# Four even chunks, another set of batched rows, and copies moved from ScalarE to VectorE

**Profile.** How to read it: one execution, slowest core, us unless ns; L and a number is a source line. 1 busy time by engine, 2 the same in 40 slices (tenths; PEclk the granted TensorE clock), 3 DMA queues, 4 the chain that set the end, 5 groups by cost and what they waited for, 6 DMA issues and landing times.

```text
span 850.5 us, 34825 instructions
## 1 busy us (share of the span) xinstructions
PE 794.3 (93%) x14212; PEld 321.6 (38%) x14212; DVE 622.9 (73%) x663; ACT 558.1 (66%) x4232; POOL 483.9 (57%) x517
## 2 busy tenths in 40 slices
PE   5788899998999999999899999998999999998988
PEld 3555554333444333333233333333333333332333
DVE  3467676897975668998775558997875568997940
ACT  0148417999911489999811469999911369999931
POOL 6777777777777777777777777777771000000000
PEclk9899999999999999999999999999999999999999
DMA  9511111111111111111111111111110000000000
GB/s 330 202 31 31 31 30 28 30 29 30 30 30 28 28 28 30 28 30 29 29 30 27 28 29 29 29 29 28 30 31 10 2 2 3 3 3 2 3 3 0
DMA packets 21626, 29.42 MB, mean 35 GB/s; under 512 B 11126, under 2 KB 11672, under 8 KB 20955
## 3 DMA queue, kind: packets, MB, share of 16 engines
q0 software_dynamic: 16384, 16.81, 11.0%
q1 hardware_dynamic: 3402, 8.79, 2.8%
q10 hardware_dynamic: 1680, 1.61, 0.6%
HBM read 27.17 MB, written 0.01 MB: 32 GB/s over the span
## 4 chain that ended last, share of the span: by engine, by line
PE 47%; ACT 39%; DVE 8%; issue 4%; DMA 1%; SPq 0%; ACTq 0%; DVEq 0%
ACT batch_prod L436 37%; PE bilinear L572 18%; PE bilinear L640 11%; PE sums L614 10%; PE bilinear L586 4%; DVE prod L491 4%; DVE batch_prod L502 3%; PE bilinear L549 3%; ACT emb_t L395 1%; PE sums L598 1%; DVE w_comb_sb L472 1%; DMA b_sb<-b_top 1%; ACT sums_sb L406 1%; DVE prod L488 1%; PE bilinear L517 0%
## 5 line engine op out<-in xcount | busy, mean ns | idle before, releaser
L491 DVE TENSOR_TENSOR prod<-bilinear,emb_t 128x1024 f32<-128x1024 f32 (+2 forms) x440 | 426.9, 1004 | 110.6 <-PE bilinear L572 106.9
L436 ACT ACTIVATE batch_prod<-batch_prod 128x64 f32<-128x64 f32 x2048 | 488.9, 240 | 27.0 <-DVE batch_prod L502 27.0
L357 POOL DMA_INDIRECT emb<-table,ids_sb x384 | 362.4, 944 | 117.0 <-issue 115.8
L572 PE MATMUL bilinear<-emb_t,k_sb 64*32 64x512 f32 (+2 forms) x7680 | 404.7, 512 | 16.9 <-ACT emb_t L395 6.0
L436 ACT ACTIVATION_READ_ACCUMULATOR batch_prod<-batch_prod 128x1 f32 x2048 | 381.5, 186 | 0.0
L572 PEld LDWEIGHTS bilinear<-emb_t,k_sb 64*32 64x32 f32 x7680 | 140.1, 108 | 225.5 <-issue 147.4
L614 PE MATMUL sums<-prod,row_sel 64*32 64x512 f32 (+2 forms) x3680 | 212.6, 511 | 11.9 <-ACT sums_sb L406 11.0
L502 DVE TENSOR_TENSOR batch_prod<-bilinear,emb_first 128x1024 f32<-128x1024 f32 x128 | 155.7, 1216 | 62.8 <-PE bilinear L586 61.9
L357 POOL DMA_INDIRECT emb_first<-table,ids_sb x128 | 120.9, 945 | 42.0 <-issue 38.6
L586 PE MATMUL bilinear<-k_sb,emb_t 64*32 64x512 f32 x2048 | 139.7, 593 | 2.0 <-ACT emb_t L395 1.4
L395 ACT ACTIVATE emb_t<-bilinear 128x512 f32<-128x512 f32 (+2 forms) x80 | 40.0, 503 | 143.4 <-PE bilinear L549 133.8
(11 more groups left out here) (25 smaller groups left out, 95.7 us busy)
## 6 DMA issues: line engine op xcount, KB each, us to landing
emb<-table,ids_sb POOLq DMA_INDIRECT x384
k_sb<-k_slots SPq DMA_DIRECT2D x2, 1088.0 KB, 17.4
emb_first<-table,ids_sb POOLq DMA_INDIRECT x128
k_sb<-k_slots SPq DMA_DIRECT2D x1, 1600.0 KB
k_sb<-k_slots SPq DMA_DIRECT2D x1, 1472.0 KB, 14.8
k_sb<-k_slots SPq DMA_DIRECT2D x1, 960.0 KB, 9.4
k_sb<-k_slots SPq DMA_DIRECT2D x1, 896.0 KB
k_sb<-k_slots SPq DMA_DIRECT2D x1, 576.0 KB, 10.7
```

The lines of the kernel that those rows point to most:

```text
L357: nc.gpsimd.indirect_dma_start(fields_of(i, j, t)[:, f % 2, :], None, tables[f], bass.IndirectOffsetOnAxis(ap=ids_sb[:, start + t, f:f + 1 ...
L436: last = nc.scalar.activation(products, products, ACT.Copy, accum_out=batch_sums[:, t, half, row + f:row + f + 1])
L491: last = nc.vector.tensor_tensor(prod[:, at:at + 2, 0:n], bilinear[:, bank:bank + 2, 0:n], emb_t[:, j:j + 1, 0:n].to_broadcast([P, 2, n]), ...
L572: last = nc.tensor.matmul(bilinear[col:col + QUARTER, bank + row // EMB, 0:n], k_sb[row:row + EMB, operand, col:col + QUARTER], emb_t[row: ...
```

**Old kernel.**

| | before |
| --- | --- |
| time, median of 3 runs (lowest to highest) | 852.25 us (851.25 to 852.27) |
| profiled execution: time, span | 852.44 us, 850.5 us |
| TensorE (PE) busy | 794.3 us, 93% |
| VectorE (DVE) busy | 622.9 us, 73% |
| ScalarE (ACT) busy | 558.1 us, 66% |
| GpSimd (POOL) busy | 483.9 us, 57% |
| chain that ended last | PE 47%, ACT 39%, DVE 8%, issue 4% |

**Task.**

```python
rows, cols = np.triu_indices(32, k=1)            # 496 pairs
p, q = e[:, rows, :], e[:, cols, :]              # e: (2048, 32, 64), gathered
pij = jnp.einsum('bpe,dpe,bpd->bp', p, kernel, q)
z = pij @ W.T + b                                # 496 -> 256
h = jnp.concatenate([z, dense_ctx], axis=1)
h = jnp.maximum(h @ W_top1 + b_top1, 0.0)        # 272 -> 512
h = jnp.maximum(h @ W_top2 + b_top2, 0.0)        # 512 -> 256
y = h @ W_top3                                   # 256 -> 1
```

**Patch.** The chunks become four of 512 rows. The batched doubles are 4 to 11 in place of 8 to 15. Batches, turns and layers get new places in the order of work. The copies of the sums and the outputs of the layers go from ScalarE to VectorE; ScalarE keeps the copies of turns and the reduces.

```diff
--- before.py
+++ after.py
@@ -17,7 +17,7 @@
 DOUBLES = NUM_FIELDS // 2
 
 
-CHUNK_TILES = (1, 3, 4, 4, 4)
+CHUNK_TILES = (4, 4, 4, 4)
 CHUNKS = [(sum(CHUNK_TILES[:i]), tiles) for i, tiles in enumerate(CHUNK_TILES)]
 NCHUNKS = len(CHUNKS)
 assert sum(CHUNK_TILES) * P == BATCH
@@ -26,8 +26,8 @@
 
 BATCHED_FIELDS = 8
 BATCHED_DOUBLES = BATCHED_FIELDS // 2
-FIRST_BATCHED = 8
-BATCHED = BATCHED_FIELDS * 2 * (DOUBLES - FIRST_BATCHED)
+BATCHED_ROWS_OF = range(4, 12)
+BATCHED = BATCHED_FIELDS * 2 * len(BATCHED_ROWS_OF)
 
 
 
@@ -41,7 +41,7 @@
 
 
 
-SLOTS = [(m, j) for m, j in OPERANDS if m < FIRST_BATCHED or j is None or j >= BATCHED_DOUBLES]
+SLOTS = [(m, j) for m, j in OPERANDS if m not in BATCHED_ROWS_OF or j is None or j >= BATCHED_DOUBLES]
 NSLOTS = len(SLOTS)
 
 
@@ -63,13 +63,18 @@
 PROD_BLOCKS = 12
 PROD_QUADS = PROD_BLOCKS // 4
 BATCH_PRODS = 3
-TURNS_AHEAD = 4
-TURN_EVERY = 4
-FIRST_LAYER = 8
+TURNED_BEFORE = 2
+FIRST_LAYER = 10
 LAYER_EVERY = 4
-FIRST_BATCH_AFTER = 20
-LAST_BATCH_BEFORE = 10
 REDUCE_LAG = 2
+
+
+TURNS_EARLY = {83: 0, 85: 1, 87: 2, 89: 3, 91: 4, 93: 5}
+TURNS = {1: 6, 4: 7, 8: 8, 12: 9, 16: 10, 20: 11, 24: 12, 28: 13, 32: 14, 36: 15}
+
+
+BATCH_FROM, BATCH_EVERY = 4, 2.5
+FIRST_BATCH_FROM, FIRST_BATCHES, THEN_FROM, THEN_EVERY = 8, 8, 16, 2.8
 
 
 
@@ -121,7 +126,7 @@
 
 def batched_row(m, c):
 
-    half, n = divmod(((m - FIRST_BATCHED) * 2 + c) * BATCHED_FIELDS, 4 * BATCHED_ROWS)
+    half, n = divmod(((m - BATCHED_ROWS_OF[0]) * 2 + c) * BATCHED_FIELDS, 4 * BATCHED_ROWS)
     return half, n // BATCHED_ROWS * 32 + BATCHED_AT + n % BATCHED_ROWS
 
 
@@ -131,7 +136,7 @@
         quad = n // 4
         for half, pair in enumerate(block_pairs(n)):
             rows[(quad // GROUP_QUADS * HALVES + half) * P + n % 4 * 32 + quad % GROUP_QUADS] = pair_index(*pair)
-    for m in range(FIRST_BATCHED, DOUBLES):
+    for m in BATCHED_ROWS_OF:
         for c in range(2):
             half, row = batched_row(m, c)
             for r in range(BATCHED_FIELDS):
@@ -142,15 +147,19 @@
 def units(i):
 
     tiles = CHUNKS[i][1]
-    batches = [(m, t) for m in range(FIRST_BATCHED, DOUBLES) for t in range(tiles)]
-    after = SLOTS.index((FIRST_BATCHED, BATCHED_DOUBLES)) if i == 0 else FIRST_BATCH_AFTER
+    batches = [(m, t) for m in BATCHED_ROWS_OF for t in range(tiles)]
+    if i > 0:
+        after = [BATCH_FROM + n * BATCH_EVERY for n in range(len(batches))]
+    else:
+        after = [FIRST_BATCH_FROM + n if n < FIRST_BATCHES else THEN_FROM + (n - FIRST_BATCHES) * THEN_EVERY
+                 for n in range(len(batches))]
     order, done = [], 0
     for s in range(NSLOTS):
         order.append(("slot", i, s))
-        while done < len(batches) and after + done * (NSLOTS - LAST_BATCH_BEFORE - after) / len(batches) <= s:
+        while done < len(batches) and after[done] <= s:
             order.append(("batch", i, batches[done]))
             done += 1
-    order += [("batch", i, b) for b in batches[done:]]
+    assert done == len(batches)
     return order
 
 
@@ -172,29 +181,28 @@
 def program():
 
     steps = [("fold", 0, 0)]
-    steps += [("turn", 0, j) for j in range(TURNS_AHEAD)]
+    turned = 0
     sums, reduces = [], []
     for at, (kind, i, which) in enumerate(ALL_UNITS):
+        if i == 0:
+            needed = max(row_of(unit) for unit in ALL_UNITS[at:at + TURNED_BEFORE] if unit[1] == 0)
+            steps += [("turn", 0, j) for j in range(turned, needed + 1)]
+            turned = max(turned, needed + 1)
         steps.append((kind, i, which))
         if kind == "slot":
             quads = [q for q in range(NQUADS) if last_slot_of_quad(q) == which]
             sums += [(at + SUM_LAG, ("sum", i, q)) for q in quads]
             if which == NSLOTS - 1:
                 sums.append((at + SUM_LAG + 1, ("join", i, 0)))
-            if i > 0 and which % TURN_EVERY == TURN_EVERY - 1 and TURNS_AHEAD + which // TURN_EVERY < DOUBLES:
-                steps.append(("turn", i, TURNS_AHEAD + which // TURN_EVERY))
-            turn = (which - NSLOTS) // TURN_EVERY + TURNS_AHEAD
-            if i + 1 < NCHUNKS and which % TURN_EVERY == TURN_EVERY - 1 and turn >= 0:
-                steps.append(("turn", i + 1, turn))
+            if i > 0 and which in TURNS:
+                steps.append(("turn", i, TURNS[which]))
+            if i + 1 < NCHUNKS and which in TURNS_EARLY:
+                steps.append(("turn", i + 1, TURNS_EARLY[which]))
             k = (which - FIRST_LAYER) // LAYER_EVERY
-            if i > 0 and which % LAYER_EVERY == LAYER_EVERY - 1 and 0 <= k < NOUTS:
+            if i > 0 and (which - FIRST_LAYER) % LAYER_EVERY == 0 and 0 <= k < NOUTS:
                 steps.append(("layer", i - 1, k))
         else:
             reduces += [(at + REDUCE_LAG * (half + 1), ("reduce", i, (*which, half))) for half in range(HALVES)]
-        if i == 0:
-            ahead = ALL_UNITS[at + 1:at + 4]
-            steps += [("turn", 0, row_of(u)) for u in ahead[-1:] if u[1] == 0 and row_of(u) >= TURNS_AHEAD
-                      and FIRST_OF_ROW[0][row_of(u)] == u]
         while reduces and reduces[0][0] <= at:
             steps.append(reduces.pop(0)[1])
         while sums and sums[0][0] <= at:
@@ -390,38 +398,10 @@
                 if i > 0:
 
                     act.wait_ge(s_prod, (i - 1) * NSLOTS + LAST_SLOT[j] + 1)
-                    if j >= FIRST_BATCHED:
+                    if j in BATCHED_ROWS_OF:
                         act.wait_ge(s_batch_prod, BATCH_USE[i - 1, (j, CHUNKS[i - 1][1] - 1)] + 1)
                 nc.scalar.activation(emb_t[:, j, 0:cols(i)], bilinear[:, ring_bank("turn", i, j), 0:cols(i)],
                                      ACT.Copy).then_inc(s_emb_t, 1)
-
-            def group_out(i, g):
-                if g < NGROUPS - 1:
-                    act.wait_ge(s_summed, i * NQUADS + GROUP_QUADS * (g + 1))
-                else:
-                    act.wait_ge(s_joined, i + 1)
-
-                wait(act, s_layer, i * NOUTS)
-                for half in range(HALVES):
-                    nc.scalar.activation(sums_sb[:, g * HALVES + half, 0:cols(i)], sums[:, half, 0:cols(i)],
-                                         ACT.Copy).then_inc(s_sums_out, 1)
-
-            def layer_out(i, k):
-                n = cols(i)
-                source = bilinear[:, ring_bank("layer", i, k), 0:n]
-                act.wait_ge(s_layer, i * NOUTS + k + 1)
-                if k == 0:
-
-                    wait(act, s_stored, i * 16)
-                if k < H1_OUTS:
-                    nc.scalar.activation(h1_sb[:, k, 0:n], source, ACT.Relu,
-                                         bias=b_comb_sb[:, k:k + 1]).then_inc(s_layer_out, 1)
-                elif k < H2_OUTS:
-                    m = k - H1_OUTS
-                    nc.scalar.activation(h2_sb[:, m, 0:n], source, ACT.Relu,
-                                         bias=b2_sb[:, m:m + 1]).then_inc(s_layer_out, 1)
-                else:
-                    nc.scalar.activation(y_sb[:, 0:n], source[0:1, :], ACT.Copy).then_inc(s_layer_out, 1)
 
             def reduce(i, m, t, c):
 
@@ -441,14 +421,8 @@
             for kind, i, which in PROGRAM:
                 if kind == "turn":
                     turn_out(i, which)
-                elif kind == "sum" and (which + 1) % GROUP_QUADS == 0:
-                    group_out(i, which // GROUP_QUADS)
-                elif kind == "join":
-                    group_out(i, NGROUPS - 1)
                 elif kind == "reduce":
                     reduce(i, *which)
-                elif kind == "layer":
-                    layer_out(i, which)
 
         @block.vector
         def _(dve):
@@ -502,11 +476,45 @@
                 nc.vector.tensor_tensor(batch_prod[:, use % BATCH_PRODS, :, :], bilinear[:, bank:bank + 2, :],
                                         first.to_broadcast([P, 2, COLS]), ALU.mult).then_inc(s_batch_prod, 1)
 
+            def group_out(i, g):
+                if g < NGROUPS - 1:
+                    dve.wait_ge(s_summed, i * NQUADS + GROUP_QUADS * (g + 1))
+                else:
+                    dve.wait_ge(s_joined, i + 1)
+
+                wait(dve, s_layer, i * NOUTS)
+                for half in range(HALVES):
+                    nc.vector.tensor_copy(sums_sb[:, g * HALVES + half, 0:cols(i)],
+                                          sums[:, half, 0:cols(i)]).then_inc(s_sums_out, 1)
+
+            def layer_out(i, k):
+                n = cols(i)
+                source = bilinear[:, ring_bank("layer", i, k), 0:n]
+                dve.wait_ge(s_layer, i * NOUTS + k + 1)
+                if k == 0:
+
+                    wait(dve, s_stored, i * 16)
+                if k < H1_OUTS:
+                    nc.vector.tensor_scalar(h1_sb[:, k, 0:n], source, b_comb_sb[:, k:k + 1], 0.0, ALU.add,
+                                            ALU.max).then_inc(s_layer_out, 1)
+                elif k < H2_OUTS:
+                    m = k - H1_OUTS
```

(11 more changed lines are left out.)

**Effect.** New time over old: 1.0036, so close to no change.

The changed kernel takes 854.99 us (median of 13 runs, 854.18 to 856.55); the kernel before takes 851.76 us beside it (13 runs, 849.62 to 854.36). The ratio is 1.0036, 95% interval 1.0025 to 1.0047: slower by 0.36%, some 3 us. The forecast was 835 us. The profiled execution took 855.48 us, with a span of 853.6 us.

The account below looks back on a forecast made before the run. The prediction took TensorE to bound the kernel, held back by ScalarE's chain in the batched stretch and by short chunks. From 852 us it took 13 for three full chunks and 5 for the first: 834, predicted as 835, range 825 to 847.

Parts of the forecast that it names:

- the end of the first chunk: Join of the first 512 rows: placed near 232 us, against about 238 us before, counted as 5 us saved.
- the last gather: First chunk: the last of its 128 gathers was expected near 155 us.
- the wait before row 12: Early first chunk: TensorE was expected to wait some 15 us for gathers.
- The gathers: First chunk: 128 gathers needed, priced at 1.22 us each from 41 in 50 us.
- ScalarE's queue: Batched work: ScalarE needs 3.8 to 3.9 us per batch against TensorE's 4.1, so ScalarE stops being the chain.
- the later chunks: Full chunks: 32 batches over 80 slots instead of 66 save 4 to 5 us each, 13 us in three.
- The same 512 rows before: Kernel before the change: these rows were taken to end at about 238 us.
- the copies on VectorE: Per chunk: eleven copies of about 0.6 us, some 7 us in 190; VectorE was expected to keep up.
- The other side: Whole kernel: the strongest opposing case, 860 us by three ways; chance of slower 0.08.
- a starved first chunk: First chunk, opposing case: starved, it ends near 250 us; part of the 860 us case, chance of slower 0.08.
- turns of the second chunk: Second chunk, opposing case: its turns wait for their gathers; part of the 860 us case, chance of slower 0.08.
- the ring of three double banks: Batched stretch, opposing case: VectorE, over 90% busy, stalls this ring; part of 860 us, chance of slower 0.08.

**Why the forecast of 835 us was wrong.**

**The main cause of the outcome** is that the first 512 rows are done at 259.1 us, 12.2 us later than before, which outweighs the 10.6 us that the last two stretches between joins win. (The join is the last step of a chunk on TensorE before its layers.) What makes them late is the new order of work and set of batched rows: with only these put into the kernel before, its chunks and copies kept, the first 512 rows were done at 261.4 us. Within that order the greatest part found is where the first eight batches stand. One follows each of slots 8 to 15, and a batch costs ScalarE 3.8 us of reduces. ScalarE was nearly idle (1.79 us busy at 43 to 75 us) and then busy from 89 to 120 us, and TensorE stood still for the copies of turned embeddings queued among and behind the reduces (3.41 and 2.05 us). With the same work and only these eight batches moved up into the wait for gathers, the kernel took 845.6 us, 1.06% less than the kernel before, and the 512 rows were done at 249.5 us, 9.7 us earlier. A part of the 9.7 us may be the clock: at 108 to 126 us 1.00 was granted in place of 0.73, and extra matmuls alone that kept the clock up ended the 512 rows 2.8 us earlier.

**Where the forecast failed: the end of the first chunk.** It was placed near 232 us and came at 259.1; this one term is off by 27 us, more than the whole error. Its working had the last gather near 155 us and some 70 us of TensorE's work left then, of the 90 us that the last four rows of doubles, 12 to 15, need; so row 12 was to begin near 135 us. Its first slot began at 157.2 us, 22 us later, and from there to the join it took 100.0 us and not 90, as eight turns and five slots of the second chunk stand in between. (155 and 70 make 225; the forecast does not say what the other 7 us up to 232 are for.) The step that failed is the wait before row 12: some 15 us for gathers had been allowed, and TensorE waited 35.0 us for them and 5.5 us for ScalarE's copies. After 88 us it waited for no gather, so the last one did not date the end. Three things were mis-sized or left out:
- *The gathers.* They were priced at 1.22 us each, from 41 in 50 us, of which one was cut by each edge of the stretch. From start to start they take 1.25 us (0.94 and a gap of 0.30). With the first one in the chain at 5.72 us and 2.4 us to land, the last of 128 is there at 168 us, not 155. More weighs that every double of the first chunk needs eight of them, so the doubles come 10 us apart, and the one that opens row 7 was turned at 87.3 us. With three quarters of the first chunk's gathers left out, and every other engine's work kept, the 512 rows were done 42 us earlier and the kernel took 812.6 us.
- *ScalarE's queue.* Its price per batch, 3.8 to 3.9 us, was used for the later chunks only. The first eight batches of the first chunk follow at every slot, an estimated 2.2 us of TensorE apart (0.86 + 0.43 + 0.86), so ScalarE has to fall behind. With 112 of its 128 reduces of these batches left out the 512 rows were done at 249.7 us and the kernel took 845.3 us.
- *The clock.* While TensorE waited for gathers, the granted clock fell to 0.61 at 21 to 43 us and 0.68 at 43 to 75 us, means of stretches at 1.2 and at 2.4 GHz, and groups of sixteen matmuls followed each other 1.70 us apart in place of 0.85. The Trainium skill ("TensorE: Matmul & The Clock Gate", section "Part 1: The HAM clock gate") lists two states of the gate, 1.2 GHz for an idle engine and 2.4 GHz for a busy one; the two paces, a factor of two apart, agree. Extra matmuls that held the clock at 1.00 up to 75 us moved the end of the 512 rows by 2.8 us only: with them TensorE waited 9.9 us for gathers and without them 35.0, so most of what the low clock costs falls into waits.

The same 512 rows before had been placed at 238 us and end at 247.0. That error makes up for 9 of the 27 us; what is left is 18 us, between the gain of some 6 us that was forecast here and the loss of 12.2.

**Right: the later chunks.** ScalarE did stop being the chain (39% of it before, 4% after), TensorE's busy time in the batched window went from 47.1 to 49.9 us of 50, and the two stretches of full chunks shrank by 5.3 us each, where 4 to 5 had been counted. The gain does not need the copies on VectorE or the four chunks: with the new rows and places alone the same two stretches were 5.6 and 6.1 us shorter. But 13 us were counted for three chunks, and only two stretches gained: the one behind the first 512 rows grew by 1.1 us, as it now runs the layers of 512 rows and not of 384. The three together won 9.5 us.

**Half right: the copies on VectorE.** That VectorE would keep up was right. Eleven outputs per chunk cost it 7.9 us (four at 682 ns, six at 751, one at 670), where 7 had been estimated, and it was busy 49.56 of 50 us in the batched window with next to no wait of TensorE. What the forecast did not ask was whether the move earns anything once the batches are spread, and it does not: with the batches spread and the copies put back on ScalarE, the last two stretches between joins were a little shorter still (190.5 and 180.8 us, against 191.0 and 181.6). With four chunks putting the copies back saved about 0.5%, of which nearly half lies before the first join and may be the clock's; with five chunks it saved nothing clear of the noise (0.9970 against 0.9964 of the time before). The Trainium skill ("VectorE: DVE Perf Modes", section "The TRN2 errata") gives 120 cycles and one per element at 0.96 GHz for VectorE from PSUM to SBUF, and 172 at 1.2 GHz for ScalarE. By these figures an estimate for 512 elements is 658 and 570 ns; the traces have 682 and 584, so the order agrees.

**The other side.** The forecast named three ways to a slower kernel of 860 us. The first, a starved first chunk ending near 250 us, is the one that happened, and even it was put too early. The other two did not: turns of the second chunk did not wait for gathers, and VectorE did not stall the ring of three double banks. Slower had been given a chance of 0.08.

**Four chunks or five.** With the batches' new places and five chunks the kernel took 0.9964 of the time before, with four 1.0036. With most reduces of the first eight batches left out it is 0.9841 against 0.9903. With the copies on VectorE the split in five is thus ahead by 0.6 to 0.7%; with the copies on ScalarE it is 0.9970 against 0.9985, a difference within the intervals. With the reduces in place and the copies on VectorE the whole difference lies after the first 512 rows, whose join ends at 259.4 us with five chunks and at 259.1 with four, and the stretch behind them, with the layers of 384 rows in place of 512, is 6.0 us shorter. What makes the remaining 4.5 us by which five chunks with few reduces end their 512 rows later than before is open.

**What to carry to other kernels.**

A rate that holds in the steady part must be checked again at the start: for each engine lay out when its inputs arrive and what its queue then holds, since an in-order queue turns a burst of cheap work into a delay of everything queued behind it. Where the first stage waits for a slow producer, work that needs only what has already arrived belongs into that wait; moving eight batches up by a few slots was worth 9.7 us here, about as much as all that the change won in its later chunks. And when a change has several parts, each needs a reason of its own: once spreading the batches had relieved ScalarE, moving its copies away earned nothing.

**What the runs showed of the hardware that was not expected.**

- An indirect gather of 128 rows of 64 float32 took 0.94 us on GpSimd with 0.30 us before the next, and landed 2.4 us after its issue. In the changed kernel the pace of 1.25 us held from 5.7 us to the last gather at 644 us, with TensorE starved in one part of it and full in the other.
- A low granted clock can be nearly free. With extra matmuls that lifted it from 0.61 and 0.68 to 1.00 over 54 us, and from 0.82 to 0.95 in the 35 us behind, the first 512 rows were done 2.8 us earlier, of 259. What the extra matmuls themselves cost was not measured.
- Two kernels whose order of work is the same up to the first copy of sums, after 200 us, were granted 0.73 and 0.91 of the clock at 108 to 126 us, and their first 512 rows ended 2.8 us apart. That is about half of the 5.9 us between the two spans, so a comparison of two engines for a copy had to be read from the later stretches.
